# Attention block with experts on 8 cores: the residual input joins the output projection's bank

**Trace summary.** One profiled execution on the slowest core, in us unless ns is written; L12 is line 12 of the kernel. 1 busy time (PEld: TensorE's weight loads), 2 busy tenths in 40 slices (PEclk: granted clock), 3 DMA queues, 4 the chain that ended last, 5 costly groups with the idle time before them and its releaser, 6 DMA issues.

```text
span 213.4 us, 4879 instructions; the slowest of 8 cores (211.2 to 213.4 us)
## 1 busy us (share of the span) xinstructions
PE 205.6 (96%) x1888; PEld 164.7 (77%) x1888; DVE 166.3 (78%) x329; ACT 148.8 (70%) x310; POOL 35.6 (17%) x55
## 2 busy tenths in 40 slices
PE   8699998999999999999999999999999999999994
PEld 8598876645554455544469999999999999999994
DVE  2475979799899998984946688888698797878552
ACT  2446343778899899898821888886888888888440
POOL 8023990000000532505001001300000000000000
PEclk9969999999999999999999999999999999999999
DMA  5883175749920004101400045545255555000001
GB/s 86 254 279 106 65 310 210 311 147 307 302 94 3 0 3 155 43 3 25 175 0 3 0 155 187 200 175 170 106 197 200 200 200 197 0 3 0 0 3 49
DMA packets 7079, 26.27 MB, mean 123 GB/s; under 512 B 1384, under 2 KB 3312, under 8 KB 5008
## 3 DMA queue, kind: packets, MB, share of 16 engines
q1 hardware_dynamic: 7056, 25.96, 35.7%
HBM read 19.98 MB, written 0.26 MB: 95 GB/s over the span
## 4 chain that ended last, share of the span: by engine, by line
PE 84%; ACT 5%; DMA 4%; DVE 3%; SPq 1%; issue 1%; DVEq 0%
PE psum L1249 21%; PE psum L1267 21%; PE psum L1180 13%; PE psum L1056 7%; PE psum L1167 7%; PE psum L994 6%; ACT prob L583 3%; DMA wk_raw<-in_wk 3%; PE psum L987 2%; PE psum L1124 2%; DVE mx L702 1%; PE psum L1071 1%; ACT o_sb L573 1%; DMA q_st<-qp_hi 1%; PE psum L1086 1%
## 5 line engine op out<-in xcount | busy, mean ns | idle before, releaser
L702 DVE TENSOR_REDUCE mx<-psum 128x2 f32<-128x800 f32 (+2 forms) x64 | 61.5, 990 | 7.3 <-PE psum L1056 6.8
L583 ACT ACTIVATE prob<-psum 128x512 f32<-128x512 f32 (+1 forms) x112 | 57.3, 571 | 10.1 <-PE psum L1167 7.7
L822 DVE TENSOR_TENSOR w_lo<-w_raw,w_hi 128x512 fp32r<-128x512 f32 x56 | 38.5, 687 | 12.0 <-ACT w_hi L567 11.8
L567 ACT ACTIVATE w_hi<-w_raw 128x512 fp32r<-128x512 f32 x64 | 40.4, 631 | 0.0
L1267 PE MATMUL psum<-w_hi,h_hi 128*128 128x256 f32 x128 | 36.1, 282 | 0.0
L1267 PE MATMUL psum<-w_lo,h_hi 128*128 128x256 f32 x128 | 35.9, 281 | 0.0
L1267 PE MATMUL psum<-w_hi,h_lo 128*128 128x256 f32 x128 | 35.9, 281 | 0.0
L1180 PE MATMUL psum<-prob,v_sb 128*17 128x256 f32 (+1 forms) x416 | 35.1, 385 | 0.5
L1249 PE MATMUL psum<-xT_hi,w_hi 128*128 128x256 f32 x128 | 33.3, 282 | 0.0
L616 ACT ACTIVATE r_sb<-psum,cols_c 128x256 f32<-128x256 f32 x64 | 30.2, 472 | 4.4 <-PE psum L1249 3.1
L1249 PE MATMUL psum<-xT_hi,w_lo 128*128 128x256 f32 x128 | 33.0, 280 | 0.0
(11 more groups left out here) (157 smaller groups left out, 272.0 us busy)
## 6 DMA issues: line engine op xcount, KB each, us to landing
w_raw<-in_W SPq DMA_DIRECT2D x16, 1024.0 KB, 5.7
k_st<-kp_hi SPq DMA_DIRECT2D x14, 200.2 KB, 2.2
k_st<-kp_lo SPq DMA_DIRECT2D x7, 200.2 KB, 2.3
ctx_raw<-in_ctxT SPq DMA_DIRECT2D x2, 400.0 KB, 9.1
q_st<-qp_hi SPq DMA_DIRECT2D x4, 128.0 KB, 2.1
ctx_raw<-in_ctxT SPq DMA_DIRECT2D x1, 402.0 KB, 6.6
ctx_raw<-in_ctxT SPq DMA_DIRECT2D x1, 399.0 KB, 9.3
k_st<-kp_hi SPq DMA_DIRECT2D x6, 50.0 KB, 1.9
```

What stands on the lines that cost most here:

```text
L567: eng.activation(dst, raw, ACT.Copy).then_inc(S_("we_hi"), 1)
L583: eng.activation(prob[gs % PR][0:r, 0:len(tiles), h, :], score_bank(gs, h)[0:r, 0:S * len(tiles)] .rearrange("p (n s) -> p n s", s=S), ACT ...
L702: eng.tensor_reduce(mx2[:, g % 2, st, :, c], slot_of(item).rearrange("p (h t) -> p h t", h=HG)[:, :, 0:real_width(c)], AX.X, ALU.max).then ...
L822: eng.tensor_tensor(dst, raw, hi.bitcast(fp32), ALU.subtract).then_inc(S_("we_lo"), 1)
```

**Starting point.**

- time, median of 3 runs: 213.76 us (213.61 to 229.56)
- profiled execution: its own time: 215.23 us
- profiled execution: span of the slowest core (core 1): 213.4 us, mean granted clock 0.992
- spans of the other cores: 211.2 to 212.3 us
- TensorE matmul busy: 205.6 us (96%)
- VectorE busy: 166.3 us (78%)
- ScalarE busy: 148.8 us (70%)
- GpSimd busy: 35.6 us (17%)

**Reference program.**

```python
def attn(q, c):                       # 16 heads of 16, model width 256
    a = softmax(heads(q @ wq + bq) @ heads(c @ wk + bk).T / sqrt(16)) @ heads(c @ wv + bv)
    return a @ wo + bo

def ffn(x):                           # 8 experts, width 1024, dense
    gates = entmax_bisect(x @ Wr + br)          # alpha 1.5
    h = relu(einsum('td,edf->etf', x, W1) + b1)
    y = einsum('etf,efd->etd', h, W2) + b2
    return einsum('etd,te->td', y, gates)

x = x + tanh(g_xattn) * attn(layernorm(x), ctx)     # x (4, 512, 256), ctx (4, 1601, 256)
x = x + tanh(g_ffn) * ffn(layernorm(x))
```

**Patch.**

- GpSimd splits x plus the gated bias into a high and a low part, in the buffers xT_hi and xT_lo, which are free at that time. TensorE adds both to bank 2 with the identity as the stationary operand (4 matmuls), ahead of the output projection, which now never clears the bank.
- The gate is multiplied into the attention rows where they are divided, and into the value bias once, early.
- VectorE's multiply and add on the finished bank is gone. Row statistics and normalising read bank 2 in PSUM.
- ScalarE copies bank 2 to x_sb after its two copies to xT_hi; expert 0's rows and the gated bias rows wait for that copy.
- The fillers fall from 8 to 4 ahead of the last part of the output projection, and from 32 to 26 behind it.

```diff
--- before.py
+++ after.py
@@ -122,6 +122,7 @@
         mpad = buf(es, "mpad", [128, ST, HG, HR_], f32r)
         rec = buf(es, "rec", [128, S])
         divided = buf(es, "divided", [128, S])
+        bias_g = buf(es, "bias_g", [128, KT])
         xs, zz, z2, gate, mean, tau_k, root, size_r, half_c = [
             buf(es, n, [128, ST, E]) for n in ("xs", "zz", "z2", "gate", "mean", "tau_k", "root", "size_r", "half_c")]
         ranked = buf(es, "ranked", [128, ST, E])
@@ -276,6 +277,10 @@
 
             return HG * (gs - 1) if gs > (NG - 1) * STEPS else HG * gs - 1
 
+        def x_part(part):
+
+            return part[:, :, :].rearrange("p k s -> p (k s)")
+
         def raw_chunk(c):
             return ctx_raw[:, KT * CHUNK[c]:KT * CHUNK[c + 1]].rearrange("p (k t) -> p k t", k=KT)
 
@@ -312,7 +317,7 @@
         NH = E * FT
         LAG = 3
 
-        WARM_START, WARM_KEYS, WARM_COPY, WARM_TURN, WARM_NORM, WARM_SPLIT = 78, 12, 2, 8, 32, 4
+        WARM_START, WARM_KEYS, WARM_COPY, WARM_TURN, WARM_NORM, WARM_SPLIT = 78, 12, 2, 4, 26, 4
         ROUTE_AT = 5
         GATE_STEPS = 22
         ROOT_STEP = 11
@@ -493,6 +498,11 @@
                         eng.wait_ge(S_("late_m_step"), (g - 1) * SPLIT_STEPS + i + 1)
                     if LO_FIRST <= g < LO_FIRST + LO_PIECES:
                         expert_lo(0, g - LO_FIRST)
+                eng.wait_ge(S_("residual_made"), 1)
+                eng.tensor_copy(x_part(xT_hi), xn[:, :, :].rearrange("p i d -> p (i d)")).then_inc(S_("x_hi"), 1)
+                eng.wait_ge(S_("x_hi"), 1)
+                eng.tensor_tensor(x_part(xT_lo), xn[:, :, :].rearrange("p i d -> p (i d)"),
+                                  x_part(xT_hi).bitcast(fp32), ALU.subtract).then_inc(S_("x_split"), 1)
                 inverse_deviation(1)
                 eng.wait_ge(S_("gate_consts"), 3 + E)
                 eng.wait_ge(S_("gate_step"), ROOT_STEP)
@@ -597,6 +607,8 @@
                     eng.wait_ge(S_("y_turned"), k + 1)
                     eng.activation(xT_hi[:, k, :], bank[k][:, 0:S], ACT.Copy).then_inc(S_("y_hi"), 1)
 
+                eng.activation(x_sb[:, :, :].rearrange("p i d -> p (i d)"), bank[2], ACT.Copy).then_inc(S_("x2_made"), 1)
+
                 def keep(e):
 
                     eng.wait_ge(S_("y_made"), (e + 1) * FT)
@@ -622,9 +634,13 @@
 
             @block.vector
             def _(eng):
+                def rows_of(n, i):
+
+                    return bank[2][:, D * i:D * i + D] if n else x_sb[:, i, :]
+
                 def row_stats(n):
                     for i in range(ST):
-                        last = eng.bn_stats(stats[:, i, :], x_sb[:, i, :])
+                        last = eng.bn_stats(stats[:, i, :], rows_of(n, i))
                     last.then_inc(S_("bn_made"), 1)
                     eng.wait_ge(S_("bn_made"), n + 1)
                     for i in range(ST):
@@ -636,7 +652,7 @@
                 def normalise(n):
                     eng.wait_ge(S_("rstd_made"), n + 1)
                     for i in range(ST):
-                        eng.tensor_scalar(xn[:, i, :], x_sb[:, i, :], mv[:, i, 0:1], rstd[:, i:i + 1],
+                        eng.tensor_scalar(xn[:, i, :], rows_of(n, i), mv[:, i, 0:1], rstd[:, i:i + 1],
                                           ALU.subtract, ALU.mult).then_inc(S_("xn_made"), 1)
 
                 def low_part(job):
@@ -692,6 +708,9 @@
                        .then_inc(S_("wr_split"), 1)
                     eng.tensor_scalar(br_half[:, :], rows_b[:, BR:BR + E], 0.5, None, ALU.mult)\
                        .then_inc(S_("br_halved"), 1)
+                    eng.tensor_scalar(bias_g[:, :], cols_c[:, BV:BV + KT], tg[:, 0:1], None, ALU.mult)\
+                       .then_inc(S_("bias_gated"), 1)
+                    eng.wait_ge(S_("bias_gated"), 1)
 
                 def maximum(g, st, c, u):
                     item = ("unit", g, st, c, u)
@@ -727,11 +746,11 @@
 
                 def parts_of_attn(k, rows):
 
-                    eng.tensor_scalar(aT_hi[rows, k, :], divided[rows, :], cols_c[rows, BV + k:BV + k + 1], None, ALU.add)\
+                    eng.tensor_scalar(aT_hi[rows, k, :], divided[rows, :], bias_g[rows, k:k + 1], None, ALU.add)\
                        .then_inc(S_("attn_hi"), 1)
 
                 def low_of_attn(k, rows):
-                    eng.scalar_tensor_tensor(aT_lo[rows, k, :], divided[rows, :], cols_c[rows, BV + k:BV + k + 1],
+                    eng.scalar_tensor_tensor(aT_lo[rows, k, :], divided[rows, :], bias_g[rows, k:k + 1],
                                              aT_hi[rows, k, :].bitcast(fp32), ALU.add, ALU.subtract)\
                        .then_inc(S_("slot_read"), 1)
 
@@ -743,7 +762,8 @@
                     eng.reciprocal(rec[rows, :], sums[rows, :]).then_inc(S_("rec_made"), 1)
                     eng.wait_ge(S_("rec_made"), k + 1)
                     eng.wait_ge(S_("slot_made"), pos_of[item] + 1)
-                    eng.tensor_tensor(divided[rows, :], values[rows, :], rec[rows, :], ALU.mult)\
+                    eng.scalar_tensor_tensor(divided[rows, :], values[rows, :], tg[rows, 0:1], rec[rows, :],
+                                             ALU.mult, ALU.mult)\
                        .then_inc(S_("o_divided"), 1)
                     eng.wait_ge(S_("o_divided"), k + 1)
                     parts_of_attn(k, rows)
@@ -761,8 +781,9 @@
                     eng.wait_ge(S_("slot_made"), pos_of[item] + 1)
                     for n in range(GP):
                         of = slice(w * n, w * n + w)
-                        eng.tensor_tensor(divided[rows, QUARTER * n:QUARTER * n + QUARTER],
-                                          values[of, :], rec[of, 0:QUARTER], ALU.mult)\
+                        eng.scalar_tensor_tensor(divided[rows, QUARTER * n:QUARTER * n + QUARTER],
+                                                 values[of, :], tg[of, 0:1], rec[of, 0:QUARTER],
+                                                 ALU.mult, ALU.mult)\
                            .then_inc(S_("o_divided"), 1)
                     eng.wait_ge(S_("o_divided"), KT + GP)
                     parts_of_attn(KT - 1, rows)
@@ -803,11 +824,6 @@
 
 
                 eng.wait_ge(S_("o_projected"), 1)
-                eng.wait_ge(S_("residual_made"), 1)
-                eng.scalar_tensor_tensor(x_sb[:, :, :].rearrange("p i d -> p (i d)"), bank[2], tg[:, 0:1],
-                                         xn[:, :, :].rearrange("p i d -> p (i d)"), ALU.mult, ALU.add)\
-                   .then_inc(S_("x2_made"), 1)
-                eng.wait_ge(S_("x2_made"), 1)
                 row_stats(1)
                 normalise(1)
                 for k in range(KT):
@@ -938,6 +954,7 @@
 
                 def bias_rows():
                     eng.wait_ge(S_("bias_made"), 1)
+                    eng.wait_ge(S_("x2_made"), 1)
                     eng.tensor_tensor(x_sb[:, :, :].rearrange("p i d -> p (i d)"),
                                       x_sb[:, :, :].rearrange("p i d -> p (i d)"), bank[0], ALU.add)\
                        .then_inc(S_("x_added"), ST)
@@ -1182,6 +1199,14 @@
                                               start=(n < PAR), stop=(n >= TN - PAR))
                     last.then_inc(S_("pv_step"), 1)
 
+                def residual():
+                    eng.wait_ge(S_("x_split"), 1)
+                    eng.wait_ge(S_("attn_hi"), 1)
+                    for part in (xT_hi, xT_lo):
+                        for i in range(ST):
+                            eng.matmul(bank[2][:, D * i:D * i + D], ident_r[:, :], x_part(part)[:, D * i:D * i + D],
+                                       start=(i == 0 and part is xT_hi), stop=False, skip_group_check=True)
+
                 def out_project(k):
 
                     whole = k < KT - 1
@@ -1193,8 +1218,7 @@
                             last = eng.matmul(bank[2][:, D * i:D * i + D],
                                               (aT_hi, aT_lo)[a][:, k, 128 * i:128 * i + 128],
                                               (wo_hi, wo_lo)[c][:, k, :],
-                                              start=(k == 0 and i == 0 and (a, c) == (0, 0)),
-                                              stop=(k == KT - 1 and a == 1), skip_group_check=True)
+                                              start=False, stop=(k == KT - 1 and a == 1), skip_group_check=True)
                     return last
 
                 eng.wait_ge(S_("proj_read"), NJ - len(LATE_V))
@@ -1220,6 +1244,7 @@
                 warm_rows = wo_hi[:, 0, :]
                 stay_warm(WARM_COPY, bank[3], warm_rows)
                 fold_last(NG - 1)
+                residual()
                 for k in range(KT - 1):
                     out_project(k)
                 stay_warm(WARM_TURN, bank[3], warm_rows)
@@ -1262,6 +1287,8 @@
                             else:
                                 eng.wait_ge(S_("x_added"), ST * e)
                     eng.wait_ge(S_("h_split"), j + 1)
```

(2 more changed lines are left out.)

**After the run.** The edit hardly moved the run time (-0.38%).

The changed kernel took 213.00 us against 213.76 us of the kernel before. Each is the median of five of eight runs; the other three of each kernel, near 229 us (in the changed kernel with two or four cores at a mean granted clock of 0.87), are slow runs, and medians and ratios here leave such runs out. The ratio is 0.9962, 95% interval 0.9951 to 0.9973: faster by 0.38%, which is 0.81 us of 213.76 us.

What follows compares the result with a forecast made beforehand. TensorE's fillers, covering a VectorE and GpSimd chain, were taken to bound the bridge, TensorE and ScalarE the rest. Terms of -0.72 and +0.24 us gave about -0.5 us, so 213.3 us, range 212.7 to 214.0 us.

Steps and rivals of the forecast that it cites:

- Filler matmuls: In the bridge on TensorE: cutting fillers from 32 to 26 takes 0.72 us off their 3.83 us.
- Divisions with three operands: On VectorE's chain in the bridge: the four last divisions gain an operand, about 0.06 us each, 0.24 us more.
- PSUM reads: In the bridge: statistics and normalising read PSUM, priced at 0 to 0.1 us.
- Sum in the bridge: Between attention and experts: 0.72 us less for fillers plus 0.24 us for divisions, about -0.5 us.
- Work off the chain: GpSimd splits and ScalarE's 0.6 us copy fit idle time; early bias-gate product delays VectorE about 0.1 us, mostly absorbed.
- The rival, a fallen clock on one core: Copy, PSUM reads or fewer fillers leave TensorE waiting, one core's granted clock falls: about 215.0 us; no separate chance given.
- The step that failed: Before and after the bridge TensorE and ScalarE bound the kernel; the sum counted no gain there.

**Why the prediction was right, and what it missed.**

The measured 0.81 us has two causes of like size. One was forecast: the bridge between attention and the experts, from the last reciprocal to the first hidden matmul, gave 0.42 us, since six filler matmuls fewer run in it. The other was not: the experts' stretch behind it gave 0.48 us, because the change's new buffer moves every later one by 32 bytes. With an unused buffer of 8 bytes per partition as the only change to the kernel before, the experts' stretch fell from 93.38 to 92.95 us and the kernel ran at 0.9980 (0.9965 to 0.9996) of its time; with the whole change but no buffer moved, the stretch was 93.34 us. The forecast of 213.3 us, range 212.7 to 214.0, rests on the bridge alone, which by itself would have given 213.34 us; the measured 213.00 us is lower by a gain that no step of it earned. That this gain was small enough to stay within the range is luck.

- **Filler matmuls, forecast 0.72 us off.** Right: 3.83 us became 3.11 us. That fillers, and not VectorE, then hold the transposes back was shown by the changed kernel with 32 of them instead of 26: its bridge took 8.02 us instead of 7.35, and its time was that of before (ratio 0.9998, 0.9981 to 1.0015). With 26 the two sides are nearly even: the first transpose still follows the fillers, the third waits for VectorE. Taking the sum off VectorE made room for the cut; alone it bought nothing. The cut alone was not run; by the trace of the kernel before it could have brought about 0.10 us, an estimate, before the second half of the rows would have been awaited.
- **Divisions with three operands, forecast 0.24 us more.** Right: 0.98 to 1.23 us, 0.25 more for four. The 0.06 us for each was taken from two rows of 512 columns that differ in more than the third operand: the three-operand one reads PSUM, the other does not. The same division of 256 columns from PSUM with two operands and with three, which differs in nothing else, took 0.42 and 0.48 us, so the size is right, but its source was partly luck.
- **PSUM reads, priced at 0 to 0.1 us.** As operations they were undersized: the statistics cost 0.01 us more, but the two normalising operations went from 0.74 to 1.00 us. Most of it is hidden behind the fillers. What was left is 0.06 us from the first transpose to the first hidden matmul (1.05 to 1.11), where the third transpose now waited for its rows; with 32 fillers it was 1.05 us.
- **Sum in the bridge, forecast about -0.5 us.** Measured -0.42 us (7.77 to 7.35).
- **Work off the chain, forecast to cost nearly nothing.** It did. The two splits on GpSimd took 0.61 and 1.28 us in its idle time, of which 12.35 us remained; ScalarE's copy took 0.61 us and left 0.50 us of idleness; the small product of bias and gate took VectorE 0.22 us, twice the 0.1 us forecast, and the stretch from the first maximum unit to the first scores was unchanged (15.05 against 15.06 us).
- **The rival, a fallen clock on one core at about 215.0 us.** It did not come: the spans of the profiled execution after lie at 210.4 to 210.8 us, at mean clocks of 0.998 to 1.000.
- **The step that failed** is that the sum puts the stretches outside the bridge at nothing, since TensorE and ScalarE bound the kernel there with the same work. TensorE did bound it, with the same instructions, and for that very reason two or three nanoseconds per matmul counted: the forecast read the diff for operations and not for the line that allocates bias_g. The hidden matmuls of odd experts came about 2.5 ns closer together (118.6 to 116.0 ns); times 192 that is 0.49 us, about the whole of the stretch's gain.

What makes the position matter is not settled. With only the second weight set and what lies behind it moved, so that the hidden tiles kept their place within 64 bytes, the odd experts' hidden matmuls started 115.9 ns apart; with only the hidden tiles moved they stayed at 118.6 ns. So it is the place of their own stationary operand, the weights. Work of other engines explains little of it: in the last expert no weights are split any more, and there these matmuls were 118.5 ns apart before and 115.6 ns after, against 118.5 to 118.7 and 115.7 to 116.4 ns in the odd experts ahead of it (core 5). For the kernel before, that agrees with the Trainium skill, page "SBUF — State Buffer", section "SBUF: two separate sides", by which TensorE's port waits on no other engine; the 0.8 ns between the odd experts after stay open. In "TensorE: Matmul & The Clock Gate", section "Back-to-back issue gap", the Trainium skill says that the spacing in a stream is set by the matmul and the weight load together, and for a single matmul by itself gives 262 cycles for 256 columns; an estimate from that figure, 109 ns at 2.4 GHz, lies below the 115.4 to 119.2 ns measured here in a stream with loads. Here the spacing also moved with the address.

**What to carry to other kernels.**

Work taken off one side of a join pays only when the other side is shortened too: here the cut fillers gave the gain, and with the fillers left as they were the bridge was 0.25 us longer than before. Where TensorE runs back to back for tens of microseconds, a new small buffer can move every later one and change the time by as much as the change under study; compare stretches between the same instructions in both traces, and repeat the allocation alone as a control. Do not take one alignment as the rule: with all operands on multiples of 64 bytes the experts' stretch was 93.00 us, with the first weight set 32 bytes off it 92.95.

**What the runs showed of the hardware that was not expected.**

- The distance of identical 128x256 fp32r matmuls depended on where their operands lie in SBUF, by up to 3 ns of 118 (118.6 against 115.4). A stretch of 93 us repeated within 0.04 us over the eight cores in every kernel but one, where one core was 0.08 us shorter. Twelve such matmuls took 1.40 or 1.42 us.
- The effect does not add up by operand. Against the 93.38 us of the experts' stretch before, the second weight set moved alone gained 0.18 us (93.20), the hidden tiles moved alone lost 0.14 us (93.52), both together gained 0.38 us (93.00).
- A third operand, one value per partition, cost a VectorE division 0.06 us per instruction at 64 columns as at 256 (four divisions 0.98 to 1.23 us; 0.42 to 0.48 us), and normalising 256 columns from PSUM instead of SBUF cost 0.13 us each (0.41 to 0.54 us).
